# Cross attention: one shift matmul over both key chunks, and denominators from key chunks added on VectorE

## What was changed

The two shift matmuls of a row group (128 columns each, one for each chunk of keys) become one of 256 columns, issued after the scores of both chunks; the start flag stays only on the first chunk. VectorE adds the two chunks of pT into a new buffer pF (eight additions of 128x256 a tile), and the ones matmuls run once over pF, after all of PV. The multiply that follows the reciprocal moves from step 6 to step 7, behind the reduction there.

```diff
         def turned_scores(t, b, g, c):
             q = slice(32 * g, 32 * g + 32)
             return pe.matmul(W[:, g % 2, c * P:(c + 1) * P], kT_of[q, t.odd, b, c * P:(c + 1) * P],
-                             qbd[q, t.odd, b * P:(b + 1) * P], start=True, stop=False, skip_group_check=True)
+                             qbd[q, t.odd, b * P:(b + 1) * P], start=(c == 0), stop=False, skip_group_check=True)
-        def shift(t, b, g, c):
+        def shift(t, b, g):
             q = slice(32 * g, 32 * g + 32)
-            return pe.matmul(W[:, g % 2, c * P:(c + 1) * P], own_batch[q, b:b + 1].to_broadcast([32, P]),
-                             shiftT[q, t.odd, :], start=False, stop=True, skip_group_check=True)
+            return pe.matmul(W[:, g % 2, :].rearrange("p (c k) -> p c k", c=2), own_batch[q, b:b + 1].to_broadcast([32, P]),
+                             bc(shiftT[q, t.odd, :], 1, 2), start=False, stop=True, skip_group_check=True)
...
                 turned_scores(t, b, theirs + 1, 0)
-                shift(t, b, theirs, 0)
-                shift(t, b, theirs + 1, 0)
                 turned_scores(t, b, theirs, 1)
                 turned_scores(t, b, theirs + 1, 1)
-                shift(t, b, theirs, 1)
-                shift(t, b, theirs + 1, 1).then_inc(turned_written.sem, 1)
+                shift(t, b, theirs)
+                shift(t, b, theirs + 1).then_inc(turned_written.sem, 1)
...
-                    for g in range(4):
-                        q = slice(32 * g, 32 * g + 32)
-                        mm = pe.matmul(SUM[q, cols], k.c("ones")[:, 0:32], pT[:, b % 2, g, c, :], start=False, stop=(c == 1),
-                                       skip_group_check=True)
+                pe.wait_ge(folded.sem, folded.at(t, 2 * b + 2))
+                for g in range(4):
+                    q = slice(32 * g, 32 * g + 32)
+                    mm = pe.matmul(SUM[q, cols], k.c("ones")[:, 0:32], pF[:, b % 2, g, :], start=False, stop=True,
+                                   skip_group_check=True)
                 mm.then_inc(pv_done.sem, 1)
...
+        def fold(r, s):
+            there, t, u = behind(r, s)
+            if there:
+                b, h = divmod(u, 2)
+                two = slice(2 * h, 2 * h + 2)
+                dve.wait_ge(exp_ready.sem, exp_ready.at(t, u + 1))
+                dve.tensor_tensor(pF[:, b % 2, two, :], pT[:, b % 2, two, 0, :], pT[:, b % 2, two, 1, :], ALU.add
+                                  ).then_inc(folded.sem, 1)
...
+                if s != 2 and s != 7:
+                    fold(r, s)
                 if s == 0 and r.turned:
                     last_key_and_parts(r)
...
+                if s == 2:
+                    fold(r, s)
                 if s == 2 and r.coming:
...
-                    link(dve.reciprocal(out_sum[:, 1, :], lanes[:, 1, :]), r, "sums")
+                    dve.reciprocal(out_sum[:, 1, :], lanes[:, 1, :]).then_inc(chain.sem, 1)
+                if s == 7 and r.ended:
+                    t = r.t + -2
+                    dve.wait_ge(chain.sem, chain.at(r.t, "sums"))
                     dve.wait_ge(heads_ready.sem, heads_ready.at(t, 0))
                     dve.tensor_tensor(out_sum[:, 0, :], lanes[:, 0, :], out_sum[:, 1, :], ALU.mult).then_inc(out_normed.sem, 1)
+                if s == 7:
+                    fold(r, s)
```

More of the change, by code:

```diff
@@ L447, in cross_attention @@
     turned_written, exp_ready = PerTile(k.sig("probs_T_written"), 8), PerTile(k.sig("exp_ready"), 8)
+    folded = PerTile(k.sig("key_halves_folded"), 8)
     last_scores, last_probs = PerTile(k.sig("last_scores"), 1), PerTile(k.sig("last_probs"), 1)
@@ L464, in cross_attention @@
     bo = k.rows(o_b, P) if has_o else None
-    ctx, kT, vS, pT, qT, qbd = (a[n] for n in ("ctx", "kT", "vS", "pT", "qT", "qbd"))
+    ctx, kT, vS, pT, pF, qT, qbd = (a[n] for n in ("ctx", "kT", "vS", "pT", "pF", "qT", "qbd"))
     negm, last, last_sum, last_p, last_pT, last_keys, vl, vl_own, sum_own, rest = (
@@ L472, in cross_attention @@
     pT = pT.rearrange("p n (t c q) -> p n t c q", t=4, c=2)
+    pF = pF.rearrange("p n (t q) -> p n t q", t=4)
     keys_of = ctx.rearrange("p n (b m) -> p n b m", b=NB)
@@ L854, in cross_buffers @@
     return k.scratch({"ctx": [P, 2, NB * KEYS], "kT": [P, 2, NB * KEYS], "vS": [P, 2, NB * 256], "pT": [P, 2, 1024],
-                      "qT": [P, P], "qbd": [P, 2, 512], "negm": [P, 2, P], "last": [P, 2, 16], "last_sum": [P, 16],
+                      "pF": [P, 2, 512], "qT": [P, P], "qbd": [P, 2, 512], "negm": [P, 2, P], "last": [P, 2, 16], "last_sum": [P, 16],
                       "last_p": [P, P], "last_pT": [P, 2, P], "last_keys": [P, 16], "vl": [P, P], "vl_own": [P, 2, 512],
```

## The program it belongs to

```python
q = relu(queries @ Wq + bq); k = relu(keys @ Wk + bk); v = relu(values @ Wv + bv)   # split into 16 heads
scores = einsum('bhqd,bhkd->bhqk', q, k) / sqrt(8)
attn = softmax(scores, axis=-1)                     # over 257 keys
y = einsum('bhqk,bhkd->bhqd', attn, v)
x = x + relu(y @ Wo + bo)
```

## Where the time went without the edit

| what | value |
|---|---|
| median of 3 (lowest to highest) | 5175.02 us (5172.45 to 5175.79) |
| profiled execution, and its span | 5168.97 us, 5167.2 us |
| TensorE, VectorE, ScalarE, GpSimd busy over the span | 89%, 61%, 42%, 36% |
| cross attention of layer 1, stretch 1510 to 2040 us: TensorE, VectorE, ScalarE busy | 493.50, 344.69, 247.06 us |
| layer 2, stretch 2580 to 3110 us | 432.78, 288.61, 240.77 us |
| layer 3, stretch 3720 to 4260 us | 529.50, 326.22, 302.06 us |

### One profiled run, no edit

How to read it: one execution, slowest core, us unless ns; L and a number is a source line. 1 busy time by engine, 2 the same in 40 slices (tenths; PEclk the granted TensorE clock), 3 DMA queues, 4 the chain that set the end, 5 groups by cost and what they waited for, 6 DMA issues and landing times.

```text
span 5167.2 us, 141323 instructions
## 1 busy us (share of the span) xinstructions
PE 4622.0 (89%) x50169; PEld 3665.1 (71%) x50169; DVE 3170.0 (61%) x9513; ACT 2153.5 (42%) x5339; POOL 1854.0 (36%) x2796
## 2 busy tenths in 40 slices
PE   6999999989999999895929999777999998988999
PEld 4777777779957777674717777665577777876776
DVE  5777777756546666465426665774466657874443
ACT  2444444422224444341305555342255555543333
POOL 3555555511013333345053443880034434430000
PEclk9999999999989999996969999898899998988999
DMA  1000000040001000000221110002211100006665
GB/s 71 18 18 18 18 17 18 18 140 2 1 17 31 31 29 29 1 0 30 76 55 34 33 33 25 0 0 55 57 34 33 33 25 1 0 0 128 142 145 133
DMA packets 112438, 199.72 MB, mean 39 GB/s; under 512 B 13315, under 2 KB 54659, under 8 KB 111259
## 3 DMA queue, kind: packets, MB, share of 16 engines
q1 hardware_dynamic: 108147, 188.67, 14.1%
q0 software_dynamic: 4096, 8.40, 0.6%
HBM read 183.29 MB, written 18.97 MB: 39 GB/s over the span
## 4 chain that ended last, share of the span: by engine, by line
PE 75%; DVE 9%; issue 6%; ACT 4%; POOL 4%; DMA 1%; POOLq 1%; DVEq 0%; ACTq 0%; SPq 0%
PE psum_banks L561 6%; PE psum_banks L3099 6%; PE psum_banks L3108 5%; PE psum_banks L566 5%; PE psum_banks L626 4%; PE psum_banks L670 4%; PE psum_banks L677 3%; PE psum_banks L1646 3%; PE psum_banks L630 3%; PE psum_banks L1681 2%; PE psum_banks L2127 2%; PE psum_banks L2794 2%; PE psum_banks L1622 2%; ACT scratch L1764 1%; PE psum_banks L2114 1%
## 5 line engine op out<-in xcount | busy, mean ns | idle before, releaser
L793 DVE TENSOR_REDUCE scratch<-psum_banks 128x2 f32<-128x514 f32 x768 | 531.6, 692 | 402.0 <-PE psum_banks L561 397.9
L712 ACT ACTIVATE scratch<-psum_banks 128x512 f32<-128x512 f32 x768 | 458.7, 597 | 490.6 <-PE psum_banks L571 478.1
L566 PE MATMUL psum_banks<-scratch 32*128 32x128 f32 x6144 | 637.8, 309 | 8.1 <-ACT scratch L712 6.1
L561 PE MATMUL psum_banks<-scratch 32*128 32x257 f32 x3072 | 571.8, 437 | 50.8 <-DVE scratch L794 50.8
L566 PEld LDWEIGHTS psum_banks<-scratch 32*128 32x128 f32 x6144 | 475.2, 185 | 17.3 <-ACT scratch L712 8.6
L3108 PEld LDWEIGHTS psum_banks<-w_L_ffn_down,scratch 128*128 128x128 f32 (+1 forms) x2560 | 335.8, 193 | 156.3 <-issue 127.3
L561 PEld LDWEIGHTS psum_banks<-scratch 32*128 32x128 f32 x3072 | 253.7, 187 | 270.9 <-issue 172.2
L3099 PE MATMUL psum_banks<-scratch,w_L_ffn_up 128*128 128x512 f32 (+1 forms) x752 | 383.7, 605 | 7.5 <-DVE scratch L3286 7.5
L3286 DVE TENSOR_TENSOR scratch<-scratch 128x512 f32<-128x512 f32 x304 | 210.3, 692 | 267.6 <-ACT scratch L3152 233.3
L3152 ACT ACTIVATE scratch<-psum_banks 128x512 f32<-128x512 f32 x320 | 190.8, 597 | 432.2 <-PE psum_banks L3099 430.9
L3108 PE MATMUL psum_banks<-w_L_ffn_down,scratch 128*128 128x128 f32 (+1 forms) x2560 | 343.0, 278 | 9.6 <-DVE scratch L3286 9.6
(11 more groups left out here) (496 smaller groups left out, 12238.8 us busy)
## 6 DMA issues: line engine op xcount, KB each, us to landing
scratch<-route_T SPq DMA_DIRECT2D x136, 512.0 KB, 7.2
scratch<-in_ctx SPq DMA_DIRECT2D x99, 514.0 KB, 3.6
scratch<-in_ctx_rows SPq DMA_DIRECT2D x130, 128.0 KB, 2.1
scratch<-route_T SPq DMA_DIRECT2D x8, 1024.0 KB, 9.0
expert_rows<-in_ctx SPq DMA_DIRECT2D x10, 512.0 KB, 16.3
scratch<-expert_rows SPq DMA_DIRECT2D x16, 192.0 KB, 2.7
expert_out<-scratch SPq DMA_DIRECT2D x16, 192.0 KB, 2.1
w_L_ffn_up<-in_L_ffn_up SPq DMA_DIRECT2D x1, 2992.0 KB
```

Source lines behind the costliest of these rows:

```text
L561: return pe.matmul(S[:, g % 2, :], qbd[q, t.odd, (s // 2) * P:(s // 2 + 1) * P], kT_of[q, t.odd, s // 2, :], start=True, stop=True)
L566: return pe.matmul(W[:, g % 2, c * P:(c + 1) * P], kT_of[q, t.odd, b, c * P:(c + 1) * P], qbd[q, t.odd, b * P:(b + 1) * P], start=True, st ...
L712: act.activation(pT[:, b % 2, 2 * h:2 * h + 2].rearrange("p t c q -> p t (c q)"), W, ACT.Exp).then_inc(exp_ready.sem, 1)
L793: dve.tensor_reduce(parts[:, r.t.odd, 2 * h:2 * h + 2, 0, b], S, X_AXIS, ALU.max, negate=True)
```

## A guess before measuring

The prediction took TensorE to set the pace in the cross attentions. Net savings of 0.25, 0.4 and 0.6 us a tile in the three layers gave 32 x 1.25 = 40 us, hence 5135 us, range 5085 to 5180.

## Timing with the edit

Run time stayed within half a per cent, down by 0.33%.

The changed kernel takes 5159.26 us (median of 11 runs, 5155.03 to 5166.23) against 5175.79 us of the kernel before (median of 11 runs beside it): ratio 0.9967, 95% interval 0.9958 to 0.9976. It is faster by 16.5 us.

The account below looks back on a forecast made before the run.

Parts of the forecast that it names:

- Half of the ones matmuls gone, 84 us if TensorE alone decided: Cross attentions, TensorE: two sets of four ones matmuls a batch become one, saving 0.88 us a tile, 84 us over 96 tiles.
- The addition of step 0 lands on the path in every tile, about 0.4 us: VectorE, step 0: the new sum goes ahead of small shift and residual operations, delaying step 2's copy about 0.4 us a tile.
- Each addition takes about 423 ns, and the other seven mostly fit into idle time: VectorE: eight sums of 128x256 a tile, each near 423 ns, 3.4 us together, mostly fitting into idle time.
- The three layers gain 0.25, 0.4 and 0.6 us a tile: First, second and third cross attention: net saving of 0.25, 0.4 and 0.6 us a tile, as VectorE has less to do in the third.
- The moved multiply gives back 0.3 us in layer 1 alone: First cross attention, gap after the reciprocal: the multiply behind the next reduction gives back some 0.3 us of 1.2.
- The joined shift gains nothing: Shift matmuls on TensorE: one pair of 256 columns streams as many columns as two pairs of 128, so no gain.
- The rival: ScalarE's exponentials hold the additions: VectorE sums wait for ScalarE's exponentials, three reductions a tile come 0.42 us later: 37 us slower, 5212 us; chance of slower 0.11.
- a set that gains nothing ahead of layer 1's gap: First cross attention: the ones matmuls saved just before the gap after the reciprocal gain nothing; a set costs 0.22 us.
- all 32 tiles of a layer: Three cross attentions: the summed saving of 1.25 us was multiplied by 32 tiles, giving 40 us.

## Review

### Why the prediction was right in its direction and wrong in its size

The prediction was 5135 us (40 us faster); measured were 5159.26 us (16.5 us faster), inside the range of 5085 to 5180, with the direction as forecast and less than half the size.

The main cause of the small gain: eight additions a tile on VectorE, in order ahead of the reductions that TensorE waits for, cost 62 us of a saving that would have been 78 us. With the additions left out, and the denominators with them, the kernel took 5097.0 us, against 5175 us before and 5159.26 us with them. The profile shows no idle time of TensorE ahead of the ones matmuls, which wait for the additions; its waits for the copies behind the reductions grew from 51 to 104 us. (A tile goes through eight steps, each with one reduction of scores, and the next step's scores wait for it.)

- *Half of the ones matmuls gone, 84 us if TensorE alone decided.* Right in kind: with no additions the tile periods fell by 0.89, 0.93 and 1.00 us, and the kernel by 78 us in all, with the joined shift and the moved multiply in it.
- *The addition of step 0 lands on the path in every tile, about 0.4 us.* Right: the distance from that step's reduction to the next grew by 0.47, 0.46 and 0.33 us. Dropping the additions of one batch (steps 7 and 0), and doubling its ones matmuls again, gave 5135.3 us, 24 us less.
- *Each addition takes about 423 ns, and the other seven mostly fit into idle time.* This is the step that failed, a term of the sum sized too small. The median was 425 ns, the mean 599: at steps 4 and 5, and in layer 2 at step 6, the addition found GpSimd at work on an operation that reads SBUF, and ended only 0.28 to 0.29 us behind that operation's end. Against the kernel without additions step 4 was 0.15 to 0.22 us longer in every layer and step 6 of layer 2 0.56 us, 32 us in all. When GpSimd's query spread of layer 2 was made to wait for the addition, the latter fell from 0.87 to 0.42 us and the kernel to 5148.3 us, 11 us less. That the same hold also lengthens step 4 is argued from the trace, where the addition took 1.33 us there, and not tested.
- *The three layers gain 0.25, 0.4 and 0.6 us a tile.* Measured 0.16, -0.10 and 0.48. Most of the miss sits in layer 2 (0.50 of 0.71 us), and most of that is the one held addition (0.40 us a tile when freed).
- *The moved multiply gives back 0.3 us in layer 1 alone, 10 us.* Too small: with the multiply back in its place and the rest of the change kept, the kernel took 5189.5 us, 30 us more, and the step after the reciprocal was 0.41, 0.41 and 0.29 us longer in the three layers: with the additions VectorE sets the pace there in all of them. That is 14 us slower than the kernel before, so even the direction hung on this operation, which the forecast had worth only a third: that it came out right was in part luck. What the move gives without the additions was not run.
- *The joined shift gains nothing.* Wrong: alone in the kernel before, it took 5162.2 us against 5175.0. Counting columns hid about 0.05 us at each of several steps, where one matmul follows the scores in place of two that are interleaved with them. Why it is 0.05 us was not taken apart.
- *The rival: ScalarE's exponentials hold the additions.* VectorE stood idle for them ahead of 25 of the 768 additions, 25 us in all, and each time behind a layer's last reduction, when no scores wait any more. The hold was real, but GpSimd's.

Added up over one tile of each layer, the forecast's terms save some 2.7 us (three times 0.88 for the ones matmuls, 0.3 for the multiply, less 0.22 for a set that gains nothing ahead of layer 1's gap), and its 1.25 us leaves 1.5 for the additions, 1.2 of them at step 0. Measured were 2.82 us saved without the additions and 2.28 us lost to them, 1.29 at step 0. So the shortfall, 0.54 us net in place of 1.25, lies in the other seven additions: 0.99 us lost in place of 0.3. That the saving without additions came out near the forecast is in part luck, as the joined shift, put at nothing, alone took 0.37 us off these three tiles. The forecast also counted all 32 tiles of a layer, where some 28 run at the steady period; that is 5 of its 40 us.

### What to carry to other kernels

When work moves from the bounding engine to one at 65%, don't weigh the totals: go through the steps of a tile and look for what stands behind each new instruction on the engine that gets it; a sum of 0.42 us was free at five of eight steps and fully paid at one. For an operation with two SBUF operands, look at what GpSimd does at that moment: here it turned 0.42 us into up to 1.33 us, and one wait that keeps the two apart was worth 11 us. Work that only frees a later result, such as a multiply behind a reciprocal, goes behind the operation that the bounding engine waits for.

### What the runs showed of the hardware that was not expected

- VectorE's addition of two SBUF operands is held for as long as a GpSimd operation runs that started before it: 1.33 us at step 4 in each of the 24 middle tiles of every layer, within 0.01 us, and its end 0.28 to 0.29 us behind GpSimd's.
- The granted clock of TensorE fell earlier behind the end of layer 1. The changed kernel there (windows; the clock is the third number from the end):

```profile
2050.00:2090.00 40.00, 33.90 (x532) 24.79 (x532) 27.21 (x75) 15.68 (x30) 10.83 (x14) 0.86 0.03 10
2090.00:2108.00 18.00, 7.98 (x77) 5.48 (x71) 4.91 (x15) 2.47 (x5) 4.87 (x8) 0.50 0.00 1
2108.00:2125.00 17.00, 14.93 (x67) 11.89 (x66) 7.54 (x23) 3.84 (x12) 5.98 (x8) 0.65 0.00 0
```

In the kernel before the clock in these stretches was 1.00, 0.69 and 0.83, with TensorE busy 35.14 us of the first against 33.90 here. From the last reduction of layer 1 to the first of layer 2 the changed kernel took 628.0 us, the kernel before 623.4, the changed kernel without its additions 623.4, and the kernel before with the joined shift alone 622.6. That the lower clock makes these 4.6 us is argued from the rows, not tested; the additions of the layer's last tiles, which run there too, are a rival.
